# A GpSimd memset behind indirect transfers, and one limit of four scatters in flight, in a graph network on one core

### What does this kernel compute?

```python
edge_index = jnp.stack([src, dst])
h = jnp.maximum(_layernorm(x, axis=-1), 0.0)
x = x + _L0_gnn_ref(h, W, b, w_ih, w_hh, b_ih, b_hh, src, dst, edge_type_4)   # 4 steps of:
#   transformed = einsum('nd,khd->knh', feat, W) + b[:, None, :]
#   msgs = transformed[etypes, src]; a = segment_sum(msgs, dst); feat = gru(a, feat)
x = x + _L1_gnn_ref(relu(layernorm(x)), ..., src, dst)        # attention over the edges
x = x + _L2_gnn_ref(relu(layernorm(x)), src, dst, 6250)       # segment_sum(h[src], dst)
# last layer
seg_sum = segment_sum(edge_attr, src, 6250)
seg_max = segment_max(edge_attr, src, 6250)
cnt = segment_sum(ones, src, 6250)
h = concatenate([seg_sum, seg_max, seg_sum / maximum(cnt, 1), u[batch]], axis=1)
x = x + relu(h @ W1 + b1) @ W2 + b2
```

### Which lines change?

Two limits, two scatters in flight up to number 288 and six from there, become one of four. GpSimd clears 128 x 256 float elements (`exB`, not in use yet) after each of the first 384 scatters. It clears 128 x 512 elements of `t32` after each of the 49 gathers of the slabs 0, 11, 12, 21, 22 and 23. Each memset waits for the one before it by a semaphore.

```diff
--- before.py
+++ after.py
@@ -66,10 +66,11 @@
 SPEC = 24
 FIRST = 25
 LANES = 10
-SPARSE, FEW, AFLOAT = 288, 2, 6
+PACED, AFLOAT = 384, 4
+BESIDE_GATES = (0, 11, 12, 21, 22, 23)
 QW = 1568
 NQ = NP // QW
-assert NCOL % GC > AFLOAT and SPARSE % GC == 0
+assert NCOL % GC > AFLOAT 
 assert LP * LC == E and LC <= SW and COLS % 512 == 0 and NP * COLS <= TRASH and ALL < MARK
 assert NS * SLAB == EC and HQ == NG * GW and NQ * QW == NP and SPEC * P + D == HQ and KT < NX <= 2 * KT
 
@@ -295,12 +296,6 @@
 
 
 TURNS, COMPARED, LAST = handed_over()
-
-
-def ahead_of(k):
-
-
-    return FEW if k < SPARSE else AFLOAT
 
 
 def scatters_on(k):
@@ -630,14 +625,19 @@
                     if g == 0 and a % 2 == 0:
                         pool.wait_ge(s_ix, a // 2 + 1)
                         pool.wait_ge(s_ct, a // 2 + 1)
-                    ahead = k - ahead_of(k)
+                    ahead = k - AFLOAT
                     if ahead >= 0:
                         pool.wait_ge(s_at[ahead % LANES], 16 * (ahead // LANES + 1))
-                    if a == ahead_of(k) and g:
+                    if a == AFLOAT and g:
                         pool.sem_inc(s_done, 1)
                     col = a * P + g
                     pool.indirect_dma_start(mat_d, bass.IndirectOffsetOnAxis(idxT[:, col:col + 1], 0),
                                             cT[:, col:col + 1], None).then_inc(s_at[k % LANES], 16)
+                    if k == PACED:
+                        pool.wait_ge(s_z, 2 + PACED)
+                    if k < PACED:
+                        pool.wait_ge(s_z, 2 + k)
+                        pool.memset(exB[:, 0:2, :], 0.0).then_inc(s_z, 1)
                     if k == EXTRA_GROUP * GC:
                         extra_placed()
                         gathered(0)
@@ -646,6 +646,7 @@
                 pool.sem_inc(s_done, 1)
                 pool.wait_ge(s_eid, 1)
                 pool.wait_ge(s_exl, 16 * 8)
+                paused = 0
                 pool.wait_ge(s_mk, (NB - 1) * NQ)
                 for k in range(2):
                     pool.wait_ge(s_cso[k], 16 * (NB - 1) * NQ // 2)
@@ -683,6 +684,10 @@
                             pool.wait_ge(s_at[at % LANES], scatters_on(at % LANES) + 16 * (at // LANES))
                         pool.indirect_dma_start(slab[n % SLABS][:, c, 0:FA], None, attr,
                                                 bass.IndirectOffsetOnAxis(eid[:, at:at + 1], 0)).then_inc(s_at[at % LANES], 16)
+                        if n in BESIDE_GATES:
+                            paused += 1
+                            pool.wait_ge(s_z, 2 + PACED + paused - 1)
+                            pool.memset(t32[:, 1:3, :], 0.0).then_inc(s_z, 1)
                 pool.wait_ge(s_cw, 32 * NSG)
                 for k in (2, 0):
                     pool.wait_ge(s_wr[k], 16 * ((NS - 1 - k) // SLABS + 1))
```

### Where does the old version spend its time?

The page is one execution under the profiler, slowest core; times in us unless marked ns, Lnnn a source line. Parts: engine busy times, 40 slices in busy tenths (PEclk is TensorE's granted clock), DMA queues, the critical chain, the costliest instruction groups (busy, mean ns, idle before and its releaser), DMA issues. The chain is left out here.

```text
span 6737.7 us, 66421 instructions
## 1 busy us (share of the span) xinstructions
PE 4382.3 (65%) x21729; PEld 2795.6 (41%) x21729; DVE 4829.6 (72%) x9853; ACT 4456.4 (66%) x2943; POOL 3852.5 (57%) x3327
## 2 busy tenths in 40 slices
PE   0120117667776555687787877779777768888856
PEld 0110113333333223476675666767667621111245
DVE  9899995777776554875566765569755588888754
ACT  0000005989998666687786777878778758888765
POOL 0006777777777776777777777878887500000070
PEclk9555557888888777898898988999889955555688
DMA  9931006888886565698796988878877635555496
GB/s 412 428 155 0 0 7 226 298 291 297 300 293 254 211 222 197 218 307 268 218 288 188 296 269 236 278 242 298 280 247 280 223 128 217 215 226 226 160 332 209
DMA packets 523233, 1589.95 MB, mean 236 GB/s; under 512 B 148178, under 2 KB 207929, under 8 KB 493190
## 3 DMA queue, kind: packets, MB, share of 16 engines
q1 hardware_dynamic: 329082, 1408.51, 58.0%
q10 hardware_dynamic: 88332, 146.04, 6.4%
q0 software_dynamic: 105472, 31.16, 3.3%
HBM read 1046.14 MB, written 539.23 MB: 235 GB/s over the span
## 5 line engine op out<-in xcount | busy, mean ns | idle before, releaser
L1034 ACT ACTIVATE full<-ring 128x3136 fp32r<-128x3136 uint8 x731 | 1997.6, 2812 | 463.0 <-PE ps_all L876 306.3
L639 POOL DMA_INDIRECT mat_d<-cT,idxT x1563 | 1638.2, 1048 | 985.1 <-issue 474.3
L876 PE MATMUL ps_all<-full,TR 128*128 128x448 f32 x8232 | 1825.4, 381 | 339.7 <-DVE full L1488 224.5
L876 PEld LDWEIGHTS ps_all<-full,TR 128*128 128x128 f32 x8232 | 1587.3, 196 | 574.3 <-issue 198.3
L684 POOL DMA_INDIRECT two<-in_edge_attr,eid x1029 | 1290.6, 1254 | 406.2 <-issue 316.6
L827 PE MATMUL ps_all<-ring,T 128*64 128x448 f16 x8232 | 989.4, 406 | 583.8 <-ACT ring L1049 583.8
L827 PEld LDWEIGHTS ps_all<-ring,T 128*64 128x64 bf16 x8232 | 535.4, 126 | 1036.0 <-issue 433.3
L684 POOL DMA_INDIRECT ring<-in_edge_attr,eid x539 | 679.2, 1260 | 190.3 <-issue 163.7
L1487 DVE CAST full<-ring 128x1568 fp32r<-128x1568 uint8 x487 | 482.4, 990 | 369.9 <-PE ps_all L876 195.5
L1048 ACT ACTIVATE ring<-ring 128x3136 uint16<-128x3136 uint8 x197 | 553.4, 2809 | 283.6 <-DMA ring<-mat_d 152.8
L2204 POOL DMA_INDIRECT two<-seg_d,endI x49 | 87.1, 1778 | 1099.8 <-issue 1099.8
(11 more groups left out here) (419 smaller groups left out, 5466.2 us busy)
## 6 DMA issues: line engine op xcount, KB each, us to landing
ring<-mat_d SPq DMA_DIRECT2D x784, 784.0 KB
mat_d<-ring SPq DMA_DIRECT2D x98, 1568.0 KB, 39.7
csum_d<-two SPq DMA_DIRECT2D x192, 784.0 KB
two<-csum_d SPq DMA_DIRECT2D x32, 3136.0 KB, 10.1
base_d<-two SPq DMA_DIRECT2D x49, 1568.0 KB
TR<-two_d SPq DMA_DIRECT2D x282, 256.0 KB, 6.0
C<-csum_d SPq DMA_DIRECT2D x17, 3136.0 KB, 10.1
C<-base_d SPq DMA_DIRECT2D x49, 800.0 KB, 11.4
```

What stands on the lines that cost most here:

```text
L639: pool.indirect_dma_start(mat_d, bass.IndirectOffsetOnAxis(idxT[:, col:col + 1], 0), cT[:, col:col + 1], None).then_inc(s_at[k % LANES], 16)
L876: mm = pe.matmul(accs[:, j, 0:GW], parts.bitcast(F32R), full[:, m % WIDES, j * GW:(j + 1) * GW].bitcast(F32R), start=first, stop=True, ski ...
L1034: act.activation(to, own, ACT.Copy).then_inc(s_ha, 1)
```

### How fast was the old version?

| | |
|---|---|
| time, median of 3 runs | 6749.47 us (6741.76 to 6749.52) |
| the profiled execution | 6739.5 us, span 6737.7 us |
| busy: PE, VectorE, ScalarE, GpSimd | 4382.3, 4829.6, 4456.4, 3852.5 us |
| scatters at line 639: first, last start | about 506, 2665.5 us |
| GpSimd waits for landed scatters | 48.7 us in 41 waits |
| GpSimd waits for the column sums between slabs 0 and 2 | 49.1 us, once |
| GpSimd waits for its slab buffers or earlier gathers | 40.5 + 26.6 us |
| VectorE, pair of lines 1191 and 1192: first sort, second sort | 688 + 684, 700 + 692 ns |

### What did the forecast say?

The prediction took GpSimd's stream of indirect transfers to bound the kernel where the change acts. It summed 6,749 + 125 (scatters) + 95 (gathers) = 6,970 us and predicted 6,960 us, range 6,780 to 7,060.

### What happened to the run time?

Run time went up by 6.1%.

The kernel takes 7,162.3 us (median of 8 runs, 7,148.6 to 7,171.6) against 6,749.5 us before (8 runs): a ratio of 1.0609, with a 95% interval of 1.0598 to 1.0621, or about 413 us more. The profiled execution has a span of 7,143.7 us, 406 more than before.

The account below looks back on a forecast made before the run.

Parts of the forecast that it names:

- What is removed is small: First 288 scatters, two afloat: waits for landings are only part of 48.7 us, so perhaps 10 us is saved.
- The memsets behind the scatters: GpSimd's first 384 scatters: memsets of 0.31 us plus 0 to 0.2 us of issue add 125 us.
- The memsets behind the gathers: GpSimd's gathers: 245 memsets add 127 to 176 us, partly swallowed by waits for slab buffers; taken as 95 us.
- the wait of 49.1 us for the column sums: GpSimd at slab 0: its 49 memsets were said to hide in a 49.1 us wait behind it.
- VectorE's 24 waits for slabs: VectorE during the gathers: said to wait 205.8 and 113.0 us for slabs, 24 times in 29 slabs.
- The gain in the second sort: VectorE's second sort: any gain is off the path, since scatters end later; 15 us in the faster case.
- The strongest way to the other side: Scatters: memset falls into 0.3 us of issue, limit of four removes waits; about 6,730 us; chance of faster 0.14.

### Why was the prediction wrong?

The forecast was 6,960 us with a range up to 7,060; the measured time is 7,162, 413 us more than before. The direction and the path (GpSimd's indirect transfers) were right, and one term was missing: what a limit of four costs where it had been six.

**Main cause of the outcome, and the failed step.** The change lowers the number of scatters in flight from six to four for all scatters from number 288 on. With the limit alone changed and no memsets, the kernel took 6,923.8 us against 6,755.5, which is 168 us more. Put back to six in the changed kernel, the limit gives back 191 us (6,971.4 against 7,162.3). The prediction said "What is removed is small", and counted the limit only as the end of the limit of two at the start, worth perhaps 10 us. That gain is there: scatter 383 (counted from 0) starts 20 us earlier with the limit alone changed. The loss behind it, 201 us up to the last scatter, stood in no term of the sum: the 48.7 us of waits for landings, found under the limits of two and six, were taken as all that landings cost. But the rows before say how deep four is: a scatter takes 1.05 us and 0.30 of issue, so they come 1.35 us apart (the prediction's 1.32 was low), and four cover 5.4 us. With the limit alone changed, GpSimd was held back 195 times beyond the issue gap, and then started 6.8 us (median) after the scatter it waited for. So in the changed kernel it waits for landings 283.7 us in 208 waits instead of 48.7 in 41, and as the first step waits for the scatters (ScalarE 471.7 us instead of 152.8), the wait goes to the end. Five in flight cost 67 us. That the loss came from scatters pushed later by the memsets is ruled out: with the memsets behind the scatters alone, the waits stayed at 46.7 us.

The Trainium skill, "DMA: Bandwidth & Descriptors", section "Anatomy of one DMA — SWDGE (gpsimd) path", puts the fixed part of a transfer that GpSimd issues at about 2 us, most of it the receipt of the write. The runs show more than that beside other traffic (6.8 us, the median above), and the measurement decides. The Trainium skill, on the same page in the section "Queues, rings and completion order", says that each DMA engine serves its queues by turns, a packet at a time. That agrees with landings that are slow only beside other traffic: with the limit of four alone there is no wait from 540 to 1,020 us, at a DMA share of 0.03, and there are 129.8 us of waits in the 730 us behind, where loads run. But no run separates the queues.

**The memsets behind the scatters.** Forecast 125 us, as 0.31 us for each of 384 memsets and up to 0.2 us of extra issue; the trace has 125, and the kernel with these alone is 122 us slower. The size was right by luck, through parts that cancel. Up to scatter 383 the memsets took 128 us, and the scatters themselves 70 us more, since they become longer beside VectorE's second sort (1.29 against 1.02 us). Issue did not grow but shrank, by 56 us, and the waits for landings by 11.

**The memsets behind the gathers.** Forecast 95 us; the trace has 100, and the kernel with these alone is 105 us slower. Here too errors cancel. One part was misread: the wait of 49.1 us for the column sums stands ahead of slab 0 (the first 49 gathers) and not behind it (last scatter at 2,665.5, first gather at 2,715.5 us), so it hides nothing of that slab's memsets; with the gathers' memsets alone it stayed at 49.6 us. The cost of one, 0.48 us on average (0.61 for the memset, less 0.14 of issue), was below the forecast of 0.52 to 0.72, which made up for it: 294 of them give 140 us, of which 22 went into shorter waits for slab buffers. (VectorE's 24 waits for slabs, too, belong to all 32 slabs and not to 29; nothing in the sum hangs on that.)

**The three parts together.** 168 + 122 + 105 = 395 us, against 413 for the whole: they add up to within 18 us, so nothing large is left unnamed. Most of the 18 fits the end of the limit of two, which brings scatter 383 forward by 20 us without memsets (1,029.8 to 1,009.2 us) and by 7 with them (1,161.5 to 1,155.0). The forecast's own parts sum to 6,970 us; why it was put at 6,960 is not said, and it makes no difference here.

**The gain in the second sort.** Forecast at most 15 us and off the path. The sorted keys are sent out at 997.5 us instead of 1,006.8, 9 us earlier. That this does not reach the end is argued and not shown: the last scatter starts 1,980 us later, and the first step waits for it.

**The strongest way to the other side.** For a faster kernel the prediction let the memset fall into the 0.3 us of issue. A memset of one element does that (6,768.1 against 6,764.0 us, no difference); one of 256 elements does not. It also called four a looser limit, which it is for the first 288 scatters alone; for the 1,275 behind them it is the tighter one.

### What carries over to other kernels?

Before a limit on transfers in flight is lowered, multiply it by the spacing of the issues and compare that with the landing time beside the heaviest other traffic: here 4 x 1.35 = 5.4 us, against landings that let the next scatter go after 6.8 us (median of those waited for), cost 168 us on a stream that set the end of a stage. The few waits found under the old limit do not show how near the landings are to it. A memset put between two indirect transfers cost its duration less 0.11 to 0.15 us of issue, and beside the sort a longer transfer behind it as well, so only one of 0.12 us was nearly free; on an engine that works back to back and is waited for, several hundred add up nearly one for one (126 us at the last scatter, 122 in the time).

### What did the hardware show that was not expected?

- Scatters of 128 elements from GpSimd beside block loads: with a limit of four, the 195 that were held back started 6.8 us (median) after the start of the one four back, 7.8 us in the case shown in the timeline. Limits of four and five cost 168 and 67 us over 1,563 scatters. From 540 to 1,020 us, with the DMA engines 0.03 busy, four in flight never waited.
- A scatter right behind a memset of 128 x 256 on GpSimd took 1.29 us on average beside VectorE's sort, against 1.02 us behind another scatter; behind a memset of one element it took 1.09, against 1.06 without memsets on the same chip. With the sort over, it took 1.00 us behind 128 x 256. Gathers behind 128 x 512 were no longer than the others (1.23 us on average, against 1.25).
- Beside the sort the issue gap ahead of a scatter fell from 0.31 to 0.16 us when a memset of 128 x 256 came before it, and to 0.20 with one element.
